# Recommendation tower: the last block's dense layers by tiles of 128 samples, and the block before's layer 1 in quarters between dots units

## The edit

Block 6's layer 1 (36 products of 256 columns) is cut into quarters of 9, one behind each of the dots units 4 to 7 of block 7; the last group of transposes now comes ahead of the first quarter. Block 7's split inputs and its hidden layer go to the space of the first two tables, `tab_hi` and `tab_lo`, free once the last one-hot lookup is done; so its layers no longer share buffers with block 6's. Its layers 1 and 2 run for each tile of 128 samples: the order on TensorE behind the dots is layer 1 of tile 0, layer 2 of block 6, layer 2 of tile 0, layer 3 of block 6, layers 1 and 2 of tile 1, layer 3. ReLU and splits follow by tile. The last tile's loads of `zT` are issued on three queues (SyncE, ScalarE, GpSimd) instead of two.

```diff
@@ -122,7 +122,9 @@
 
 LATE_LAYER2_AT, LATE_LAYER3_AT = 0, 1
 
-LATE_LOAD_Z_AT, LATE_LAYER1_AT = 1, 3
+LATE_LOAD_Z_AT, LATE_GROUP_AT = 1, 3
+
+LATE_LAYER1_AT = (4, 5, 6, 7)
 
 LOAD_Z_AT = 1
 
@@ -187,6 +189,11 @@
 
         samples = [emb[:, k, :].rearrange("p (b s) -> p b s", s=SLOT) for k in range(2)]
 
+
+        last_z_hi, last_z_lo = [x[:, 0, 0:3 * BLK // D, :].rearrange("p c d -> p (c d)").rearrange(
+            "p (c b) -> p c b", c=3) for x in (tab_hi, tab_lo)]
+        last_h1_hi, last_h1_lo = [x[:, 1, :, :].rearrange("p c d -> p (c d)").rearrange("p (m b) -> p m b", m=M1)
+                                  for x in (tab_hi, tab_lo)]
 
         Y_ROWS, Y_COLS = PAD * (QUAD - 1) + 1, BLK // QUAD
 
...
@@ -281,14 +297,16 @@
 
         last_quarters = [ps[:, i, 0:BLK] for ps in (tile_ps, onehot_ps) for i in range(2)]
 
+        ALL_PARTS = PARTS * (lookup(LAST, NO - 1) + 1)
+
+        def tile_cols(q):
+            return slice(q * P, (q + 1) * P)
+
         def y_ps(b):
-            return dots_ps if b == LAST - 1 else mlp_ps
+            return dots_ps[:, 0] if b == LAST - 1 else dots_ps[:, 1] if b == LAST else mlp_ps[:, 0]
 
         def hidden2(b):
             return h2 if b < LAST else zT
-
-        def y_at(b):
-            return h2[0:Y_ROWS, 0, 0:Y_COLS] if b < LAST else zT[0:Y_ROWS, 2, 0:Y_COLS]
 
         @block.sync
         def _(sp):
...
@@ -391,7 +412,7 @@
             sp.wait_ge(z_split, 3 * LAST)
             sp.wait_ge(last_out[TILES - 1], 16 * QUAD)
             for c, dst, src in z_loads_tile(TILES - 1):
-                if c < 2:
+                if c == 0:
                     sp.dma_start(dst, src).then_inc(last_z_in[c], 16)
             store_y(LAST - 1)
             sp.wait_ge(y_out, 16 * LAST)
@@ -488,23 +509,37 @@
                 nc.scalar.activation(h1_hi[:, 2 * k:2 * k + 2, :].rearrange("p m b -> p (m b)"),
                                      mlp_ps[:, k, :], ACT.Relu).then_inc(h1_hi_ready, 1)
 
-            def relu1_quarter(m):
-
-                act.wait_ge(mlp_ps_full, MLP_STEPS * LAST + m)
-                nc.scalar.activation(h1_hi[:, m, :], last_quarters[m], ACT.Relu).then_inc(h1_hi_ready, 1)
+            def relu1_tile(q):
+
+                if q == 0:
+                    act.wait_ge(mask_used, ALL_PARTS)
+                for m in range(M1):
+                    act.wait_ge(last_layer1_full, M1 * q + m + 1)
+                    nc.scalar.activation(last_h1_hi[:, m, tile_cols(q)], last_quarters[m][:, tile_cols(q)], ACT.Relu
+                                         ).then_inc(last_h1_hi_ready, 1)
 
             def relu2(b):
-                if 0 < b < LAST:
+                if b > 0:
                     act.wait_ge(y_out, 16 * b)
 
-                for m in range(M2 if b < LAST else M2 - 1):
+                for m in range(M2):
                     act.wait_ge(mlp_ps_full, MLP_STEPS * b + M1 + m + 1)
-                    nc.scalar.activation(hidden2(b)[:, m, :], mlp_ps[:, m, 0:BLK], ACT.Relu, bias=b2_sb[:, m:m + 1]
+                    nc.scalar.activation(h2[:, m, :], mlp_ps[:, m, 0:BLK], ACT.Relu, bias=b2_sb[:, m:m + 1]
                                          ).then_inc(mlp_ps_empty, 1)
 
+            def relu2_tile(q):
+
+                act.wait_ge(last_layer2_full, M2 * q + 1)
+                nc.scalar.activation(zT[:, 0, tile_cols(q)], mlp_ps[:, 0, tile_cols(q)], ACT.Relu, bias=b2_sb[:, 0:1]
+                                     ).then_inc(last_relu2_done, 1)
+
             def empty_y(b):
-                act.wait_ge(mlp_ps_full, MLP_STEPS * (b + 1) + (M1 if b == LAST - 1 else 0))
-                nc.scalar.copy(y_at(b), y_ps(b)[0:Y_ROWS, 0, 0:Y_COLS]).then_inc(mlp_ps_empty, 1)
+                act.wait_ge(mlp_ps_full, MLP_STEPS * (b + 1))
+                nc.scalar.copy(h2[0:Y_ROWS, 0, 0:Y_COLS], y_ps(b)[0:Y_ROWS, 0:Y_COLS]).then_inc(mlp_ps_empty, 1)
+
+            def empty_last_y():
+                act.wait_ge(last_y_full, 1)
+                nc.scalar.copy(zT[0:Y_ROWS, 2, 0:Y_COLS], y_ps(LAST)[0:Y_ROWS, 0:Y_COLS]).then_inc(last_y_done, 1)
 
             def split_w1_hi():
                 act.wait_ge(w1_in, 16 * 4)
@@ -534,14 +569,16 @@
                 for u in range(UNITS):
                     t = TILES * b + u // UNITS_TILE + 1
                     for g in GROUPS_AT[u % UNITS_TILE]:
-                        if t < NT and g < groups(t) and not (b == LAST and u == LATE_LAYER1_AT):
+                        if t < NT and g < groups(t) and not (b == LAST and u == LATE_GROUP_AT):
                             if t == TILES and g == 0:
 
                                 act.wait_ge(lo_ready, NO)
                             empty_group(t, g)
                     empty_dots(b, u)
-                    if b == LAST and u == LATE_LAYER1_AT:
+                    if b == LAST and u == LATE_GROUP_AT:
                         empty_group(NT - 1, NGR - 1)
+                    if b == LAST and u == LATE_LAYER1_AT[2]:
+                        relu1(LAST - 1, 0)
                     if b < LAST:
                         for f, h in unit_parts(u):
                             if h == PARTS - 1 and (f % 2 == 1 or f == NO - 1):
@@ -582,14 +619,18 @@
             for s in range(QUAD // 2, QUAD):
                 act.dma_start(*last_store(TILES - 1, s)).then_inc(last_out[TILES - 1], 16)
 
-            for k in range(M1 // 2):
-                relu1(LAST - 1, k)
+            relu1(LAST - 1, 1)
+            relu1_tile(0)
+            act.wait_ge(last_out[TILES - 1], 16 * QUAD)
+            for c, dst, src in z_loads_tile(TILES - 1):
+                if c == 1:
+                    act.dma_start(dst, src).then_inc(last_z_in[c], 16)
             relu2(LAST - 1)
-            for m in range(M1):
-                relu1_quarter(m)
+            relu2_tile(0)
             empty_y(LAST - 1)
-            relu2(LAST)
-            empty_y(LAST)
+            relu1_tile(1)
+            relu2_tile(1)
+            empty_last_y()
 
         @block.vector
         def _(dve):
@@ -645,15 +686,16 @@
             def split_z_tile(q, c):
                 if q == 0:
                     if c == 0:
+                        dve.wait_ge(mask_used, ALL_PARTS)
                         dve.wait_ge(late_dense_in, 16)
                     dve.wait_ge(late_z_in[c], 32 if c == 2 else 16)
                 else:
                     dve.wait_ge(last_z_in[c], 32 if c == 2 else 16)
-                k, cols = K_ROWS[c], slice(q * P, (q + 1) * P)
-                nc.vector.tensor_copy(z_hi[0:k, c, cols], zT[0:k, c, cols]).then_inc(z_hi_ready, 1)
-                dve.wait_ge(z_hi_ready, 3 * (LAST + q) + c + 1)
-                nc.vector.tensor_tensor(z_lo[0:k, c, cols], zT[0:k, c, cols], z_hi[0:k, c, cols].bitcast(f32),
-                                        ALU.subtract).then_inc(z_split, 1)
+                k, cols = K_ROWS[c], tile_cols(q)
+                nc.vector.tensor_copy(last_z_hi[0:k, c, cols], zT[0:k, c, cols]).then_inc(last_z_hi_ready, 1)
+                dve.wait_ge(last_z_hi_ready, 3 * q + c + 1)
+                nc.vector.tensor_tensor(last_z_lo[0:k, c, cols], zT[0:k, c, cols],
+                                        last_z_hi[0:k, c, cols].bitcast(f32), ALU.subtract).then_inc(last_z_split, 1)
 
             def split_h1(b, k):
                 dve.wait_ge(h1_hi_ready, M1 // 2 * b + k + 1)
@@ -661,14 +703,16 @@
                 nc.vector.scalar_tensor_tensor(lo, mlp_ps[:, k, :], 0.0, hi.bitcast(f32), ALU.max,
                                                ALU.subtract).then_inc(h1_split, 1)
 
-            def split_h1_quarter(m):
-                dve.wait_ge(h1_hi_ready, M1 // 2 * LAST + m + 1)
-                nc.vector.scalar_tensor_tensor(h1_lo[:, m, :], last_quarters[m], 0.0, h1_hi[:, m, :].bitcast(f32),
-                                               ALU.max, ALU.subtract).then_inc(h1_split, 1)
-
-            def relu2_half():
-                dve.wait_ge(mlp_ps_full, MLP_STEPS * LAST + M1 + M2)
-                nc.vector.tensor_scalar(hidden2(LAST)[:, 1, :], mlp_ps[:, 1, 0:BLK], b2_sb[:, 1:2], 0.0, ALU.add,
+            def split_h1_tile(q):
+                for m in range(M1):
+                    dve.wait_ge(last_h1_hi_ready, M1 * q + m + 1)
+                    nc.vector.scalar_tensor_tensor(last_h1_lo[:, m, tile_cols(q)], last_quarters[m][:, tile_cols(q)],
+                                                   0.0, last_h1_hi[:, m, tile_cols(q)].bitcast(f32), ALU.max,
+                                                   ALU.subtract).then_inc(last_h1_split, 1)
+
+            def relu2_half(q):
+                dve.wait_ge(last_layer2_full, M2 * q + 2)
+                nc.vector.tensor_scalar(zT[:, 1, tile_cols(q)], mlp_ps[:, 1, tile_cols(q)], b2_sb[:, 1:2], 0.0, ALU.add,
                                         ALU.max).then_inc(relu2_half_done, 1)
 
             dve.wait_ge(cmp_iota, 1)
@@ -702,14 +746,16 @@
                         split_w2_lo()
             for c in range(3):
```

(99 more changed lines are left out.)

## The program it belongs to

```python
e = jnp.stack([tbl_0[ids[:, 0]], ..., tbl_26[ids[:, 26]]], axis=1)      # 2048 x 27 x 128
dot = jnp.einsum('bnd,bmd->bnm', e, e)
z = dot.reshape(2048, 27 * 27)[:, idx]                                   # the 351 pairs i < j
h = jnp.concatenate([z, dense_ctx], axis=1)                              # 351 + 16 = 367
h = jnp.maximum(h @ W_top1 + b_top1, 0.0)                                # 512
h = jnp.maximum(h @ W_top2 + b_top2, 0.0)                                # 256
y = h @ W_top3
```

## Baseline

| | |
|---|---|
| time, median of 3 (lowest to highest) | 367.57 us (366.88 to 368.25) |
| profiled execution: its time / its span | 371.53 us / 369.7 us |
| PE busy | 331.0 us, 90% |
| DVE / ACT / POOL busy | 255.1 (69%) / 132.6 (36%) / 256.7 us (69%) |
| mean granted TensorE clock | 0.982 |

### Its profile

The page is one execution under the profiler, slowest core; times in us unless marked ns, Lnnn a source line. Parts: engine busy times, 40 slices in busy tenths (PEclk is TensorE's granted clock), DMA queues, the critical chain, the costliest instruction groups (busy, mean ns, idle before and its releaser), DMA issues.

```text
span 369.7 us, 14425 instructions
## 1 busy us (share of the span) xinstructions
PE 331.0 (90%) x6326; PEld 306.4 (83%) x6326; DVE 255.1 (69%) x774; ACT 132.6 (36%) x236; POOL 256.7 (69%) x276
## 2 busy tenths in 40 slices
PE   0877859879999999999999999999999999977486
PEld 0876749769899989998999899998999999966475
DVE  4899949698876778757976597677966697601042
ACT  2364522533233343342434333343334333342122
POOL 5877777777777777777777777777777777774010
PEclk9999998999999999999999999999999999998789
DMA  5979883347734654357443753356434753264130
GB/s 168 244 208 241 194 189 88 82 91 162 158 81 94 147 157 97 83 116 147 133 89 83 168 148 83 98 129 165 98 92 100 149 137 83 68 150 103 26 62 2
DMA packets 55053, 45.43 MB, mean 123 GB/s; under 512 B 34621, under 2 KB 48996, under 8 KB 54991
## 3 DMA queue, kind: packets, MB, share of 16 engines
q1 hardware_dynamic: 40567, 24.19, 28.3%
q0 software_dynamic: 8640, 17.44, 20.5%
q10 hardware_dynamic: 5784, 2.87, 2.8%
HBM read 38.36 MB, written 6.12 MB: 120 GB/s over the span
## 4 chain that ended last, share of the span: by engine, by line
PE 50%; POOL 15%; DVE 14%; DMA 9%; issue 8%; SPq 2%; ACT 2%; DVEq 0%
POOL rows L419 15%; PE onehot_ps L730 13%; PE onehot_ps L732 11%; DVE mask L605 10%; PE dots_ps L758 8%; PE tile_ps L742 4%; DMA idb<-ids_onehot 4%; PE mlp_ps L764 4%; PE mlp_ps L766 3%; PE mlp_ps L765 3%; DVE tab_lo L612 3%; DMA rows<-tbl,idx 2%; DMA emb<-tbl 2%; DMA zT<-dots_dram 1%; SPq L300 1%
## 5 line engine op out<-in xcount | busy, mean ns | idle before, releaser
L419 POOL DMA_INDIRECT rows<-tbl,idx x262 | 251.8, 961 | 81.9 <-issue 77.5
L605 DVE TENSOR_SCALAR mask<-idb,cmp 125x256 fp32r<-125x256 int32 x680 | 212.3, 383 | 40.8 <-PE onehot_ps L732 21.4
L730 PE MATMUL onehot_ps<-mask,tab_hi 125*128 125x256 f32 x680 | 177.1, 299 | 22.9 <-DVE mask L605 12.9
L732 PE MATMUL onehot_ps<-mask,tab_lo 125*128 125x256 f32 x680 | 167.6, 284 | 0.0
L730 PEld LDWEIGHTS onehot_ps<-mask,tab_hi 125*128 125x128 f32 x680 | 130.8, 192 | 29.2 <-DVE mask L605 16.1
L732 PEld LDWEIGHTS onehot_ps<-mask,tab_lo 125*128 125x128 f32 x680 | 131.4, 193 | 0.0
L453 ACT COPY emb<-tile_ps 128x512 f32<-128x512 f32 (+1 forms) x66 | 43.9, 666 | 60.6 <-PE tile_ps L742 53.8
L758 PEld LDWEIGHTS dots_ps<-emb 128*27 128x27 f32 x4096 | 46.1, 104 | 21.7 <-issue 17.8
L758 PE MATMUL dots_ps<-emb 128*27 128x27 f32 x4096 | 56.2, 193 | 7.7 <-issue 5.9
L444 ACT COPY emb<-onehot_ps 128x512 f32<-128x512 f32 (+1 forms) x46 | 36.7, 798 | 53.4 <-PE onehot_ps L732 53.3
L742 PE MATMUL tile_ps<-ident,rows 128*128 128x128 f32 x262 | 40.0, 275 | 2.1 <-DMA rows<-tbl,idx 1.9
(11 more groups left out here) (59 smaller groups left out, 172.8 us busy)
## 6 DMA issues: line engine op xcount, KB each, us to landing
idb<-ids_onehot SPq DMA_DIRECT2D x85, 128.0 KB
emb<-tbl SPq DMA_DIRECT2D x11, 448.0 KB
dots_dram<-dots SPq DMA_DIRECT2D x26, 182.2 KB
rows<-tbl,idx POOLq DMA_INDIRECT x262
zT<-dots_dram ACTq DMA_DIRECT2D x13, 117.0 KB
dots_dram<-dots SPq DMA_DIRECT2D x6, 108.0 KB, 3.0
zT<-dots_dram ACTq DMA_DIRECT2D x6, 104.0 KB
emb<-tbl SPq DMA_DIRECT2D x11, 52.0 KB
```

Of the source, the lines that this page charges most:

```text
L419: nc.gpsimd.indirect_dma_start(rows[:, n % RING, i, :], None, tables[feature][:, :], bass.IndirectOffsetOnAxis(idx[:, at:at + 1], 0)).then ...
L605: made = nc.vector.tensor_scalar(mask[0:VP, n % MASK_RING, c, :], idb[0:VP, k % IDB_RING, :], cmp[0:VP, at:at + 1], None, ALU.is_equal)
L730: nc.tensor.matmul(out, tab_hi[0:VP, f, at, :], mask[0:VP, k % MASK_RING, c, :], start=(at == 0), stop=False)
L732: done = nc.tensor.matmul(out, tab_lo[0:VP, f, at, :], mask[0:VP, k % MASK_RING, c, :], start=False, stop=(at == CHUNKS - 1))
```

## A guess before measuring

No engine bounds the last 35 us throughout; from dots ending at 348, TensorE's terms reach 361.3, then 369.2 against about 366.1; with 0.2 us back from the last ReLU, 2.9 us slower: 370.5 us, range 362.5 to 382.

## On the chip

New time over old: 1.0067, so slower.

The changed kernel takes 370.76 us (median of 13 runs, 369.86 to 371.65), the kernel before 368.48 us (13 runs, 365.97 to 369.68): ratio 1.0067, 95% interval 1.0047 to 1.0086, so 2.3 us slower. The two profiled spans are nearly equal, 369.4 and 369.7 us, because the first trace of the kernel before is of a long execution (371.53 us against its median of 368.5; the profiled execution of the changed kernel took 371.21 us against 370.76).

A forecast was written before the change was run, and what follows sets the result against it.

The forecast's parts named there:

- Step 1: Block 7's dots: with the last gather's transposes earlier, the last unit ends near 348 us, 1.2 us before the old 349.2.
- The start of unit 4 near 338.4 us: Block 7's dots: transposes could run at about 337, so unit 4 could start near 338.4 us instead of 341.06.
- Step 2: Block 7's layers 1 and 2: a 128-column product is taken at 0.12 us, the cost of a 256-column one.
- Step 3: Behind the dots: TensorE's layers run from 348 us to 361.3, then 4.3 + 0.7 + 2.9 more, ending layer 2 at 369.2.
- The quarter: Behind the last dots unit: the remaining quarter of block 6's layer 1 takes 1.9 us.
- the first tile's layer 1: Block 7, first tile of 128 samples: layer 1 takes 4.9 us, partly at the low clock.
- the wait of 0.7 us ahead of the last tile's layer 2: Second tile's layers: the 0.7 us term in 4.3 + 0.7 + 2.9.
- The third queue: Block 7's loads: saves under a microsecond of loading, off the path if TensorE is behind.
- The rival in which a narrow product takes half, 0.06 us: Block 7's layers: work nearly unchanged, first tile fills the load wait, kernel takes 363 us; chance of faster overall 0.30.
- The rival at a lowered clock: Block 7's layers: narrow products cost 0.21 us, end some 13 us later, near 381 us; chance of slower overall 0.60.

## Afterwards

### Why the prediction came out right in its sum and wrong in two of its steps

The forecast was 370.5 us, 2.9 us slower; measured were 370.76 us and 2.3 us slower. In the table the end of the dots is the start of the copy of block 7's last dots unit, in us of the trace; the other times are in us too.

| trace | dots end | from there to the end | block 7's layer 1 starts after the dots end | and takes | at a clock of |
|---|---|---|---|---|---|
| before (three) | 349.2, 345.6, 343.6 | 20.5, 20.7, 20.6 | 8.7, 8.9, 8.8 | 4.5 each | full |
| whole change | 346.95 | 22.45 | 1.1 and 12.0 (two tiles) | 4.0 and 4.1 | full |
| tiles alone | 346.4 | 25.3 | 3.9 and 14.9 (two tiles) | 4.1 and 4.1 | full |
| quarters alone | 347.1 | 22.3 | 8.95 | 6.0 | 0.62 |
| quarters, new buffers and queues, last layers at 256 columns | 347.5 | 22.4 | 9.2 | 6.0 | 0.57 |
| first two quarters moved | 345.7 | 22.3 | 9.0 | 6.0 | 0.63 |
| last two quarters moved | 347.1 | 20.5 | 8.7 | 4.5 | full |

**The main cause.** The stretch behind the dots became 1.8 us longer, and nothing was won ahead of it to pay for that. Three traces of the kernel before took 20.5 to 20.7 us from the end of the dots to the end of the kernel, the changed kernel took 22.45: 1.8 of the 2.3 us. By subtraction, an estimate that sets one trace of the changed kernel against the medians, the other 0.5 us lies ahead of it. In the changed kernel it is TensorE's own work that is longer there: it waits only 0.6 us before the last ReLU and keeps the full clock, but has 120 products of 0.111 us, 13.3 us, where 60 of 0.118 us, 7.1 us, stood before. So the first tile's layers fill the wait, as they could, with work that the tiling itself has added, and the last tile's layer 1 starts 1.9 us after its inputs are split. The kernel before had room: in its third trace TensorE waits 3.5 us behind the dots and is done as soon after them as in the first, where it waits 1.3 us and computes part of the time at half the clock.

**Neither part of the change is the cause alone.** With the quarters and the last layers at 256 columns the kernel is no faster (370.56 us, ratio to the kernel before 1.0090, against 370.76 us and 1.0067), so the doubled number of products does not explain the loss by itself. The quarters alone (block 6's layer 1 between units 4 to 7, block 7's layers as before) made the kernel 0.98% slower (0.67 to 1.29%). In those two kernels block 6's layer 1 no longer fills two waits of TensorE, one for the last gather and one while block 7's last dots go to DRAM and come back. The waits behind the dots (4.7 and 4.9 us) delay block 7's layer 1 by at most 0.5 us; what is lost is that it then takes 6.0 us instead of 4.5, as part of it runs at half the clock. The tiles alone (block 7's layers by tiles, block 6's layer 1 in its old place) lose most: ratio 1.0286 (1.0201 to 1.0371), with 25.3 us behind the dots. Put on top of the tiles, the quarters gain, down to 1.0067 and 22.45 us, since they take 9 products out of a stretch in which TensorE hardly waits. So the two parts do not add up, and the sign of one depends on the other.

**Step 1, the last dots unit would end near 348 us, 1.2 us earlier than before: wrong.** The start of unit 4 near 338.4 us was right (338.5), and the copy at 346.95 us was a little earlier than forecast. The comparison was wrong: 349.2 us was one long execution with three stalls (1.7, 3.1 and 2.0 us). Two further traces of the same kernel ended their dots at 345.6 and 343.6 us, ahead of the changed kernel. The 27 products that now lie between the units took 5.1 us (2.2, 1.6 and 1.3 us), more than the 2.3 us that the earlier start had won over the second trace, whose one stall of 2.0 us they replace. Moving all 36 products behind the dots instead ended them only 0.8 us sooner than with the quarters, since stalls of 2.3 and 2.0 us came back.

**Step 2, a 128-column product costs nearly as much as a 256-column one (0.12 us): right.** It took 0.111 us, against 0.118 us. Cut once more into 64 columns it still took 0.11 us. The Trainium skill, "TensorE: Matmul & The Clock Gate", section "LDWEIGHTS (loading the stationary operand)", gives the time to load a stationary operand, in ns, as its number of columns divided by 1.2; for the 128 columns here that makes an estimate of 107 ns. The trace agrees at the full clock (0.111 us a product). At a granted clock of 0.50 products of 64 and of 256 columns take 0.213 us, nearly twice that, and there the measurement decides. That the weight load sets the price was not isolated.

**Step 3, TensorE's layers would last 21.2 us from the end of the dots to the last ReLU: too long.** They took 19.0 us (346.95 to 365.9). The quarter took 1.1 us, not 1.9, and the first tile's layer 1 took 4.0 us, not 4.9, both because the clock was full from 343.3 us on; the wait of 0.7 us ahead of the last tile's layer 2 did not occur, since the ReLUs and splits of 128 columns were done in time (layer 1 ended and layer 2 began at 363.03 us). The terms up to the last tile also add up to 361.2 us, not the 361.3 stated, which changes nothing.

So the sum held by luck: the dots were to gain 1.2 us and lost 0.5, an error of 1.7 us, and it was met by one of 2.2 us in the length of the layers. The third queue was rightly held to be off the path, as the last tile's inputs lay ready for 1.9 us.

**The rival in which a narrow product takes half, 0.06 us, did not occur. The rival at a lowered clock, in which each takes 0.21 us, did in part**, in other kernels: with the tiles and without the quarters three of four runs took 373.6, 375.7 and 379.1 us, at mean granted clocks of 0.985, 0.974 and 0.970, and with products of 64 columns each took 0.21 us for most of the last 48 us (402.8 us in all).

**What stays open.** Whether both halves of the move are needed. With only the first two quarters moved the ratio was 1.0009 (0.9978 to 1.0040), with only the last two 0.9983 (0.9949 to 1.0017). But these two were measured on another chip than the four quarters, where the kernel before itself took 369.2 us and not 366.5, and the end of the dots varies from one execution of a kernel to the next by more than the effect. Open too is why the low clock falls into block 7's layer 1. Waits came ahead of it in three traces (the quarters alone, with the last layers at 256 columns, and with the first two quarters moved), but in the third trace of the kernel before two waits of 1.7 us were followed by the full clock. The three traces with the long layer 1 are also of executions 1.2 to 1.3 us above the median of their kernels, so how often layer 1 takes 6.0 us is not known.

### What to carry to other kernels

Work that an engine does while a gather or a store and load is in flight can be free; before moving it closer to its data, ask which wait it fills and what will stand there afterwards. Cutting columns in half to start earlier has to pay for the price of a narrow product; here that was 0.111 us against 0.118, so two tiles cost TensorE nearly twice one block. Test the parts of a change also with the other parts in place: here the quarters lost alone and gained beside the tiles. Take the base of a prediction from more than one execution where the profiled one lies above its median: here the profiled execution held a stall of 3.1 us between two units that two further traces did not have.

### What the runs showed of the hardware

- A product (fp32r, 128-column weights) takes 0.11 us at 64 and at 128 columns and 0.118 us at 256, at full clock; at a granted clock of 0.50 it takes 0.213 us at 64 and at 256 columns.
- With 64-column products the granted clock fell to 0.50 while TensorE was busy without a gap, and the kernel (one run) lost 19 us beyond the 13 us of the added products. TensorE shown as busy is thus no guarantee of the full clock.
- The unnamed stalls between dots units come every 128 matmuls with their 128 weight loads, 256 instructions: 124, 128 and 4 matmuls with 2.3 and 2.0 us between them when nothing else stood there (four transposes come ahead of the 124), and 105, 128 and 23 with 3.1 and 2.0 us in the first trace of the kernel before (in its other two traces the first of these crossings cost nothing: 233 and 23). The instruction queue moves packets of 16 KB (50 of them, 0.82 MB), and TensorE's 6326 matmuls and as many weight loads are 49.4 times 256 instructions; the kernel with 64-column products has 6506 of each, 50.8 times 256, and 51 packets. One of these packets starts within 0.6 us of the beginning of each of these stalls. The Trainium skill, "Runtime: NRT & Kernel Launch", section "Instruction fetch mechanics", says that instructions are refilled in blocks of 16 KiB, 256 instructions; the spacing agrees. It calls the crossing mostly hidden; here, in a stretch of short matmuls, the stalls at that spacing took 2 us or more, up to 3.1. That the fetch is what TensorE waits for was not isolated.
